# A three-layer interaction kernel: the first rows scaled ahead of W1's split, the first two steps written out, W2's relayout moved to the 32nd gather

## The edit

- VectorE scales tile 0's rows in two parts (columns 0 to 3, then the rest) ahead of W1's split; the first part has a semaphore of its own (`s_xin0`). The first 32 gathers also have their own (`s_gather0`).
- W1 and W2 are cut into five pieces instead of four. W1's pieces are split between the first groups, by ScalarE and VectorE, and TensorE waits for each piece at the group that needs it.
- Steps -1 and 0 are written out on each engine, with groups of layers 0 and 1 interleaved. The turn of layer 1's first output, with what belongs to it, moves into step 1.
- ScalarE issues W2's relayout once 32 gathers have landed, ahead of the first products. W2's splits in step 1 stand at D groups 4 to 8 instead of 3 to 6.

```diff
-        PIECES = [[(0, KT[0])]] + 2 * [[(8, 16), (0, 8), (16, ODD), (ODD, KT[1])]]
-        W_DONE = [1, 5, 9]
+        PIECES = [[(0, KT[0])]] + 2 * [[(8, 16), (0, 8), (16, 24), (24, ODD), (ODD, KT[1])]]
+        W_DONE = [1, 6, 11]
+        PACE = 32
-        W2_AT = {3: 0, 4: 1, 5: 2, 6: 3}
-        W2_NEEDED = {("D", 6): 6, ("P", 4): 7, ("D", 8): 8, ("D", 11): 9}
+        W2_AT = {4: 0, 5: 1, 6: 2, 7: 3, 8: 4}
+        W_NEEDED = [{("P", 0): 1},
+                    {("D", 0): 2, ("P", 2): 3, ("D", 2): 4, ("D", 4): 5, ("D", 5): 6},
+                    {("D", 6): 7, ("P", 4): 8, ("D", 8): 9, ("D", 10): 10, ("D", 11): 11}]
...
 # GpSimd
             for m in range(FIELDS):
-                gather(m)
+                gather(m, s_gather0 if m < PACE else s_gather)
...
-            step(-1, 1, 0)
-            step(0, 0, 0, range(1, 10))
-            step(1, 1, 0, range(10, BEFORE))
+            product(-1, 1, 1)
+            low(-1, 0)
+            low(-1, 1)
+            product(0, 0, 0)
+            product(0, 0, 1)
+            low(0, 0)
+            low(0, 1)
+            for m in range(1, 4):
+                gather(m)
+            product(0, 0, 2)
+            product(0, 0, 3)
+            low(0, 2)
...
+            step(1, 1, 0, range(9, BEFORE))
 # TensorE
-            step(-1)
-            step(0)
+            multiply(-1, "P", 0)
+            multiply(-1, "P", 1)
+            turn(0, 0, -1)
+            multiply(0, "P", 0)
+            multiply(0, "P", 1)
+            multiply(0, "D", 0)
+            multiply(0, "D", 1)
+            multiply(0, "P", 2)
+            multiply(0, "D", 2)
+            multiply(0, "D", 3)
+            turn(0, 1, 0)
+            multiply(0, "D", 4)
+            multiply(0, "D", 5)
+            multiply(0, "P", 3)
 # ScalarE
             split_weights(0, 0)
-            for n in range(len(PIECES[1])):
-                split_weights(1, n)
+            act.wait_ge(s_gather0, 16 * PACE)
             rows_of_weights(act, 2, w2)
             high(-1, "P", 0)
-            step(-1)
-            step(0)
+            high(-1, "P", 1)
+            high(0, "P", 0)
+            split_weights(1, 0)
+            split_weights(1, 1)
+            low_copy(0, 0, -1)
+            take(0, 0)
+            spread(0, 0, -1)
+            high(0, "P", 1)
+            split_weights(1, 2)
+            high(0, "D", 0)
+            split_weights(1, 3)
+            high(0, "D", 1)
+            split_weights(1, 4)
...
 # VectorE
             split_weights(0, [0])
-            split_weights(1, range(len(PIECES[1])))
-            first_scale()
-            dve.wait_ge(s_xin, 2)
+            dve.wait_ge(s_small, 16)
+            dve.wait_ge(s_gather0, 16 * PACE)
+            dve.wait_ge(s_gather, 16 * (FIELDS - PACE))
+            first_scale(0, EARLY, s_xin0)
+            dve.wait_ge(s_xin0, 2)
             lay_out_pairs(0)
             turn(0, EARLY, s_xt0)
             lay_out_pairs(1)
             first_layer0(0, (prod_d[0], prod_d[1]))
+            first_scale(EARLY, DIM, s_xin)
+            first_biases()
+            dve.wait_ge(s_xin, 3)
             turn(EARLY, DIM, s_xt)
             first_layer0(1, (prod_d[2], acc[2]))
+            split_weights(1, [0, 1])
             dve.wait_ge(s_fc, 32)
             evacuate(0, 0)
+            split_weights(1, [2])
             product(0, 0, 0)
             product(0, 0, 1)
-            step(0, 0, [])
+            product(0, 0, 2)
+            low(0, 0)
+            split_weights(1, [3])
+            product(0, 0, 3)
+            low(0, 1)
+            split_weights(1, [4])
...
```

More of the change, by code:

```diff
@@ L82, in step_order @@
 def step_order(i):
[L84 to L87, removed]
+    return [g for g in ORDER if layer_of(*g) in present(i)]
 def p_num(i, k):
@@ L215, in rec_kernel @@
         s_ids_in = sem("ids_loaded")
+        s_xin0 = sem("first_inputs_scaled")
         s_xt0 = sem("first_inputs_turned")
@@ L224, in rec_kernel @@
         s_idx = sem("idx_copied")
+        s_gather0 = sem("first_rows_gathered")
         s_gather = sem("rows_gathered")
@@ L487, in copy_idx, with gather @@
                 waited()
-            def gather(m):
+            def gather(m, done=s_gather):
                 nc.gpsimd.indirect_dma_start(
                     out=raw[:, m * EMB_COLS:(m + 1) * EMB_COLS], out_offset=None, in_=table,
-                    in_offset=bass.IndirectOffsetOnAxis(ap=idx[:, m:m + 1], axis=0)).then_inc(s_gather, 16)
+                    in_offset=bass.IndirectOffsetOnAxis(ap=idx[:, m:m + 1], axis=0)).then_inc(done, 16)
             def scale(tile, reuse):
-                pool.wait_ge(s_gather, tile * (16 * FIELDS) + 16 * FIELDS)
+                pool.wait_ge(s_gather, tile * (16 * FIELDS) + 16 * (FIELDS - PACE))
                 waited()
@@ L572, in _ @@
             for m in range(FIELDS):
-                gather(m)
+                gather(m, s_gather0 if m < PACE else s_gather)
             pool.wait_ge(s_ids, 8)
-            pool.wait_ge(s_gather, 16 * FIELDS)
+            pool.wait_ge(s_gather0, 16 * PACE)
+            pool.wait_ge(s_gather, 16 * (FIELDS - PACE))
             copy_idx(1, 1)
@@ L579, in _ @@
             product(-1, 1, 0)
-            step(-1, 1, 0)
-            step(0, 0, 0, range(1, 10))
-            step(1, 1, 0, range(10, BEFORE))
+            product(-1, 1, 1)
[10 more added lines that the diff above has]
+            low(0, 2)
+            for m in range(4, 7):
+                gather(m)
+            product(1, 1, 0)
+            low(0, 3)
+            for m in range(7, 9):
+                gather(m)
+            step(1, 1, 0, range(9, BEFORE))
             with pool.Fori(0, TILES - 1) as k:
@@ L632, in multiply @@
                     pe.wait_ge((s_hbuf[0], s_hbuf[1], s_dot[2])[layer], c)
[L633 to L636, removed]
+                if isinstance(i, int) and c == 0 and (kind, g) in W_NEEDED[layer]:
+                    pe.wait_ge(s_wlo, W_NEEDED[layer][(kind, g)])
                 for n, t in enumerate(tiles):
@@ L660, in step @@
                         turn(0, i + 1, i)
+                    if (kind, g) == ("D", 1) and isinstance(i, int) and i == 1:
+                        turn(1, 0, 0)
                     if (kind, g) == ("D", 10) and 1 in layers:
                         turn(1, i, i)
[L663 to L666, removed]
             def first_inputs(c, banks):
@@ L812, in step @@
                 layers = present(i)
-                inner = not (isinstance(i, int) and i < 1)
                 p_groups = [g for kind, g in step_order(i) if kind == "P"]
@@ L825, in step @@
                         high(i + 1, kind, 0 if 0 in present(i + 1) else 2)
-                    elif layers == (0,):
-                        high(i + 1, kind, 0)
                     if isinstance(i, int) and i == 1 and kind == "D" and g in W2_AT:
@@ L831, in step @@
                         low_copy(2, i - 2, i - 1)
-                    if (kind, g) == ("D", 3) and 1 in layers and inner:
+                    if (kind, g) == ("D", 0) and isinstance(i, int) and i == 1:
+                        low_copy(1, 0, 0)
+                    if (kind, g) == ("D", 1) and isinstance(i, int) and i == 1:
+                        take(1, 0)
+                    if (kind, g) == ("D", 3) and 1 in layers:
                         spread(1, i - 1, i - 1)
@@ L835, in step @@
                         low_copy(0, i + 1, i)
-                    if (kind, g) == ("P", 3) and layers == (0, 1):
-                        take(0, i + 1)
-                        spread(0, i + 1, i)
                     if (kind, g) == ("D", 6) and 0 in layers:
@@ L850, in step @@
                         dense_weights_high(1)
[L851 to L857, removed]
             def dense_weights_high(n):
@@ L874, in _ @@
             split_weights(0, 0)
-            for n in range(len(PIECES[1])):
-                split_weights(1, n)
+            act.wait_ge(s_gather0, 16 * PACE)
             rows_of_weights(act, 2, w2)
             high(-1, "P", 0)
-            step(-1)
-            step(0)
+            high(-1, "P", 1)
[11 more added lines that the diff above has]
+            split_weights(1, 4)
+            high(0, "P", 2)
+            low_copy(0, 1, 0)
+            high(0, "D", 2)
+            high(0, "D", 3)
+            take(0, 1)
+            high(0, "P", 3)
+            high(0, "D", 4)
+            high(0, "D", 5)
+            spread(0, 1, 0)
+            high(1, "P", 0)
             step(1)
@@ L935, in _, with first_scale, first_biases @@
             nc.vector.memset(xin[:, :, M_ALL:XT_COLS], 0.0).then_inc(s_pad, 1)
-            def first_scale():
-                dve.wait_ge(s_small, 16)
-                dve.wait_ge(s_gather, 16 * FIELDS)
+            def first_scale(a, b, done):
                 rows = raw[:].rearrange("p (m d) -> p d m", d=EMB_COLS)
                 v, more = val[:, 0:FIELDS], M_ALL - FIELDS
[L943 to L946, removed]
```

(28 more changed lines are left out.)

## What the kernel has to compute

```python
inputs = emb[feature_ids] * feature_vals[:, :, None]            # 1024 x 39 x 16
h = inputs
for i in range(3):                                              # Ws[i]: 200 x (39*39, 100*39, 100*39)
    x = jnp.einsum('bhd,bmd->bhmd', h, inputs).reshape(B, -1, 16)
    x = relu(jnp.einsum('bcd,oc->bod', x, Ws[i]) + bs[i][None, :, None])
    if i != 2: h, direct = x[:, :100], x[:, 100:]
    else:      direct = x
    finals.append(direct)
cin = jnp.sum(jnp.concatenate(finals, axis=1), axis=-1)
d = relu(relu(inputs.reshape(B, -1) @ dnn_W0.T + dnn_b0) @ dnn_W1.T + dnn_b1)
out = (jnp.concatenate((cin, d), axis=1) @ fc_W.T + fc_b)[:, 0] + jnp.sum(input_biases, axis=1)
```

## The kernel as it stood

| | before |
|---|---|
| median of 3 runs | 2768.95 us (2767.6 to 2770.64) |
| profiled execution, its own time | 2769.01 us |
| profiled execution, its span | 2767.2 us |
| mean granted TensorE clock | 0.99 |
| PE busy | 2654.6 us (96%) |
| DVE busy | 2275.8 us (82%) |
| POOL busy | 2250.2 us (81%) |
| ACT busy | 1825.3 us (66%) |

### Profiler output for the unedited kernel

One profiled execution on the slowest core, in us unless ns is written; L12 is line 12 of the kernel. 1 busy time (PEld: TensorE's weight loads), 2 busy tenths in 40 slices (PEclk: granted clock), 3 DMA queues, 4 the chain that ended last, 5 costly groups with the idle time before them and its releaser, 6 DMA issues.

```text
span 2767.2 us, 66658 instructions
## 1 busy us (share of the span) xinstructions
PE 2654.6 (96%) x17928; PEld 2645.3 (96%) x17928; DVE 2275.8 (82%) x4580; ACT 1825.3 (66%) x4774; POOL 2250.2 (81%) x1912
## 2 busy tenths in 40 slices
PE   0699999999999999999999999999999999999998
PEld 0599999999999999999999999999999999999997
DVE  2688888888888888888888888888888888888874
ACT  1366666666666667666666766676676666667653
POOL 5788888888888888888888888888888888877753
PEclk9799999999999999999999999999999999999999
DMA  9754554545444454544545454444545445453431
GB/s 163 168 135 113 134 133 119 138 111 143 123 130 126 117 149 112 136 118 126 140 117 138 112 142 124 125 131 117 149 113 135 119 126 141 117 137 112 135 107 28
DMA packets 199913, 349.82 MB, mean 126 GB/s; under 512 B 66631, under 2 KB 118696, under 8 KB 199614
## 3 DMA queue, kind: packets, MB, share of 16 engines
q1 hardware_dynamic: 181758, 339.69, 44.9%
q0 software_dynamic: 10496, 2.88, 2.9%
q10 hardware_dynamic: 7488, 5.80, 0.7%
HBM read 344.29 MB, written 14.17 MB: 130 GB/s over the span
## 4 chain that ended last, share of the span: by engine, by line
PE 94%; SPq 2%; DMA 2%; DVE 1%; issue 1%; POOL 0%; ACT 0%; POOLq 0%; ACTq 0%; DVEq 0%
PE acc L618 61%; PE acc L619 28%; PE acc L642 2%; PE hrep L653 1%; DMA lin<-w 1%; SPq L312 1%; DMA odd<-lin 0%; DVE W L991 0%; PE hrep L719 0%; SPq L302 0%; SPq L317 0%; PE acc L697 0%; PE acc L698 0%; PE acc L699 0%; PE hrep L721 0%
## 5 line engine op out<-in xcount | busy, mean ns | idle before, releaser
L618 PE MATMUL acc<-W,xhi_d 128*128 128x400 f32 x5632 | 1734.0, 367 | 13.7 <-DVE xlo_d L1016 12.4
L619 PE MATMUL acc<-W,xlo_d 128*128 128x200 f32 x5632 | 1436.5, 255 | 0.0
L1016 DVE TENSOR_TENSOR xlo_d<-prod_d,xhi_d 128x512 fp32r<-128x512 f32 (+1 forms) x1536 | 983.2, 640 | 206.7 <-ACT xhi_d L772 202.6
L1008 DVE TENSOR_TENSOR prod_d<-hrep,xrep 128x512 f32<-128x512 f32 (+1 forms) x1536 | 1038.7, 677 | 109.2 <-ACT hrep L808 38.3
L539 POOL TENSOR_TENSOR xlo_p<-prod_p,xhi_p 128x512 fp32r<-128x512 f32 (+1 forms) x768 | 955.1, 1244 | 171.1 <-ACT xhi_p L766 122.7
L619 PEld LDWEIGHTS acc<-W,xlo_d 128*128 128x128 f32 x5632 | 1080.7, 192 | 0.0
L618 PEld LDWEIGHTS acc<-W,xhi_d 128*128 128x128 f32 x5632 | 1061.7, 189 | 15.3 <-DVE xlo_d L1016 13.6
L772 ACT ACTIVATE xhi_d<-prod_d 128x512 fp32r<-128x512 f32 (+1 forms) x1536 | 886.4, 578 | 229.3 <-PE acc L619 220.7
L618 PE MATMUL acc<-W,xhi_p 128*128 128x400 f32 x2944 | 917.2, 363 | 9.5 <-POOL xlo_p L539 9.5
L533 POOL TENSOR_TENSOR prod_p<-hrep_s,xrep 128x512 f32<-128x512 f32 x512 | 668.1, 1305 | 168.7 <-ACT hrep_s L803 121.4
L619 PE MATMUL acc<-W,xlo_p 128*128 128x200 f32 x2944 | 751.9, 255 | 0.0
(11 more groups left out here) (90 smaller groups left out, 925.0 us busy)
## 6 DMA issues: line engine op xcount, KB each, us to landing
xrep<-xs SPq DMA_DIRECT2D x384, 384.0 KB, 3.6
l0x<-xs SPq DMA_DIRECT2D x378, 136.5 KB
xrep<-xs SPq DMA_DIRECT2D x384, 128.0 KB, 3.9
xrep<-xs SPq DMA_DIRECT2D x128, 336.0 KB
xrep<-xs SPq DMA_DIRECT2D x128, 64.0 KB
l0x<-xs SPq DMA_DIRECT2D x378, 19.5 KB
raw<-table,idx POOLq DMA_INDIRECT x328
W<-lin SPq DMA_DIRECT2D x2, 2100.0 KB
```

Of the source, the lines that this page charges most:

```text
L618: pe.matmul(bank[:, 0:2 * OUTS], hi, w, start=first, stop=last, skip_group_check=True)
L619: return pe.matmul(bank[:, 0:OUTS], lo, w[:, 0:OUTS], start=False, stop=last, skip_group_check=True)
L1008: nc.vector.tensor_tensor(to, h, xrep[:, (par + layer - 1) % 2, a:a + count, :], ALU.mult).then_inc(s_prod_d, 1)
L1016: op = nc.vector.tensor_tensor(xlo_d[:, slot, 0:split], bank[:, 0:split], xhi_d[:, slot, 0:split].bitcast(F32), ALU.subtract)
```

## Timing with the edit

Change in run time: -0.22%.

| | after |
|---|---|
| median of 10 runs | 2763.59 us (2756.58 to 2768.07); the kernel before beside it 2769.44 us |
| ratio to before | 0.9978, 95% interval 0.9968 to 0.9987 |
| profiled execution, its own time | 2763.91 us |
| profiled execution, its span | 2762.1 us |
| DVE busy | 2294.7 us (83%), 18.9 us more |

The change takes 5.85 us off by the medians, 0.2%. Single executions of either kernel spread over 7 to 12 us, so single places in the traces are compared too, one trace of each kernel. First the same landmarks in the chain of waits after; columns are start us, us, what.

The account below looks back on a forecast made before the run. TensorE was taken to bound the kernel from about 139 us on, so only the start could gain: 9 us from W2 landing earlier plus 1.5 us from its splits, 10.5 us off 2768.95, gives 2758.5 us, between 2751 and 2764.

Parts of the forecast that it names:

- the forecast 10.5 us: Whole kernel: 9 us from W2 landing earlier plus 1.5 us from the splits, off 2768.95 us, giving 2758.5 us.
- the stated range: Whole kernel's time after the change: between 2751 and 2764 us, around the predicted 2758.5 us.
- The event that was given 0.85: Whole kernel faster by over 0.2%, chance 0.85; within 0.2% had 0.11 and slower 0.04.
- The change is worth what it takes off the start, once.: TensorE bounds the kernel from about 139 us on; the change acts only ahead of that point.
- Scaling about 12 us earlier frees the first products and stores.: Start: first rows scaled at about 60.5 instead of 72.66 us, freeing 12 us for products, layer 0 matmuls, input stores.
- The last rows come one to three us late and W1 at 68 to 74 us, as W2's relayout runs beside them.: Start: W2's relayout starts near 50 instead of 63.67 us, inside W1's load and beside the last gathers.
- W2 lands 9 us earlier.: W2's load, ahead of step 1's splits: lands near 111 instead of 120.27 us, about 9 us earlier.
- The argument from spare DMA time: Ahead of W2, DMA engines had spare time in only two stretches, 9.3 us, so not all 12 us reach the end.
- The splits between products get 1 to 2 us shorter.: After W2 lands: one more D group passes before its first split, five smaller pieces follow; 1 to 2 us off 18.9.
- its unbroken run (18.9 us): Before the change, splits between products take 18.9 us from W2's landing at 120.27 us until TensorE runs without a break.
- Sum: 9 + 1.5 = 10.5 us.: Whole kernel: W2's earlier landing, 9 us, plus shorter splits, 1.5 us, taken off 2768.95 us.
- The strongest way to the other side: the relayout slows gathers and W1, and W1's pieces hold ScalarE and VectorE up in order.: Start: the slowing costs as much as early scaling gains (12 us); kernel at 2770 to 2773 us; slower had chance 0.04.

## Review

### Why the prediction held its direction and missed its size

What made the kernel faster, by a median of 5.85 us (ratio 0.9978, 0.9968 to 0.9987), is the earlier scaling of the first rows: they were complete at 60.1 us and waited for VectorE until 72.7 us, behind W1's split. Moving the scaling alone ahead, with all else as before, gave ratios of 0.9979 and 0.9984 in two batches, 5.6 and 4.5 us; the rest of the change adds nothing to that which is clear of the noise. With the scaling and W2's relayout both moved ahead and W1 still split in one go, the gain was gone but for 1 us (0.9996, 0.9987 to 1.0005).

What kept the whole change from giving the forecast 10.5 us is mainly waiting: VectorE's splits of W2 (low half = W - high half, both operands in SBUF) run beside GpSimd's products and stand still while those run, more often than in the kernel before. With one of the two operands in PSUM instead, the changed kernel took 2756.62 us, ratio 0.9948 (0.9935 to 0.9962); the kernel before with the same exchange took 2767.72 us, 0.9983 (0.9974 to 0.9992).

The measured time, 2763.59 us, lies 0.4 us inside the upper end of the stated range. The event that was given 0.85, a gain of over 0.2%, is met by the median (0.22%) but not by the whole interval (0.13 to 0.32%).

Point by point:

- *The change is worth what it takes off the start, once.* Right. From 139 us on, TensorE's waits add up to 11.0 us before and 12.5 us after; all but one of them, of 1.6 and 2.8 us, lie in the last 270 us.
- *Scaling about 12 us earlier frees the first products and stores.* Right: 60.83 against 72.59 us, and the first matmul with W at 71.82 against 82.13 us.
- *The last rows come one to three us late and W1 at 68 to 74 us, as W2's relayout runs beside them.* The rows were 0.8 us late. W1's landing can't be read in the changed kernel, where ScalarE turns to it only at 74.5 us; with scaling and relayout both early but W1 split in one go it was seen at 68.9 us, against 63.66 before. W1's landing also varies by itself: with the relayout behind it, it came at 62.6 to 70.1 us in five profiles.
- *W2 lands 9 us earlier.* Too much, by about 1 to 2.5 us as far as the traces show. The first part of its load was issued 9.9 us earlier (86.24 against 96.16 us) and the last part 8.2 us earlier (105.55 against 113.78). In the changed kernel the landing itself can't be read, as ScalarE comes to W2 without a pause at 112.87 us, 7.4 us earlier than before; with the operand in PSUM ScalarE did wait for it, until 113.81 us, 6.5 us earlier than before. The argument from spare DMA time had also left out that the DMA share was 0.82 from 110 to 120 us.
- *The splits between products get 1 to 2 us shorter.* This is the step that failed. From ScalarE's first split of W2 to W2's last tile in step 1 it was 28.9 us before and 29.4 us after, 0.5 us longer. The sum took the splits at the length that they have when GpSimd is idle. Five splits were stretched: 4.38, 3.90, 3.82, 4.63 and 2.96 us, where the same shapes take 0.97, 1.82, 1.82, 1.82 and 0.36 us. That is 12.9 us of VectorE's time, 3.4 us of it on a piece of W1, split in step 0 beside GpSimd. Before, the splits lost 3.2 us. With one operand in PSUM the same stretch took 24.4 us in the kernel before and 19.9 us in the changed one: the new order is worth 4.5 us there, and the waiting, with what the clock loses by it, takes 9.5 us in the changed kernel against 4.5 us before. The forecast counted from W2's landing to TensorE's last pause ahead of its unbroken run (18.9 us). By that mark it is 25.2 us after (112.87 to 138.03), but at that pause TensorE has not done the same work in the two kernels.
- *Sum: 9 + 1.5 = 10.5 us.* With the waiting out of both kernels, the last tile of W2 leads by 10.4 us, and the ratios give 9.7 us. This is near the forecast by luck: it is 5.9 us at ScalarE's first split of W2 and 4.5 us from there on, where 9 and 1.5 had been added.
- *The strongest way to the other side: the relayout slows gathers and W1, and W1's pieces hold ScalarE and VectorE up in order.* It did not turn the sign in the change. But a close relative of it is real: with W2's relayout issued only when W1 is there, six of twelve executions of the changed kernel took 2773.8 to 2775.6 us. In the one of them that was profiled, W1 landed 3.7 us later than in the kernel before, and ScalarE was then held by its issues until 82.1 us while products lay ready from 69 us.

The wait can be seen in the trace of the kernel before if one compares lengths: a split of 128x2400 took 4.66 us beside GpSimd (at 129.00 us), against 2.66 us with an operand in PSUM, and one of 64x200 took 1.34 us where another of the same shape took 0.36. It was there to be read ahead of the prediction.

That GpSimd is the cause is shown by the exchange of the operand and by the times of GpSimd's instructions. It is also what the Trainium skill, "SBUF — State Buffer", section "Who interferes with whom", leads one to expect: a VectorE instruction with two inputs in SBUF contends with a GpSimd instruction that reads SBUF. The trace agrees: the splits with both operands in SBUF stretch from 1.82 to between 3.8 and 4.6 us, those with one in PSUM take 1.82 us. By the Trainium skill, "SBUF — State Buffer", section "SBUF: two separate sides", whichever of the two starts first holds the shared ports until its instruction ends. The trace differs in one point, and the measurement decides: the split that was begun at 114.45 us waited for the GpSimd instruction under way and also for the next one, which started at 115.39 and ran until 116.65 us.

What stays open is how the 5 us divide that the exchange gave the kernel before by W2's last tile: 3.2 us of waiting were seen, and its start happened to be 1.0 us earlier (first matmul with W at 81.11 against 82.13 us). Open too is what TensorE's half clock at the start costs. The granted clock of the stretches adds up to 37.6 us at half the full clock before 155 us in the kernel before and 44.4 us in the changed one, 20.5 and 30.7 us with the operand in PSUM; no run held this apart from the waiting.

### What to carry to other kernels

Before splitting work into pieces and weaving it into a pipeline, ask what runs on the partner engine at the new place: a VectorE instruction with both operands in SBUF had its 1.82 us beside an idle GpSimd and 3.8 to 4.6 us beside a busy one. Put such work where GpSimd waits anyhow, as the kernel before did with W1 (three splits in 6.18 us, none of them stretched), or, where it can't be moved, have one operand in PSUM. And count the issues of transfers as work of the engine that issues them: issue them where that engine has nothing ready to do.

### What the runs showed of the hardware

- A VectorE instruction with two operands in SBUF, begun while GpSimd ran, was held until GpSimd's instructions that followed each other without a gap were through (114.45 to 116.65 us, two of them), and then took its own length. GpSimd's next gather waited in its turn: 2.40 us instead of 0.99. The compared instruction with one operand in PSUM neither waited nor held the gather up. The other way round, a GpSimd product begun 0.5 us behind such a split took 2.48 us instead of 1.3 (122.34 us in the kernel before).
- Eight issues of the same relayout (3 MB) took ScalarE 7.3 us behind W1's load in the kernel before (63.67 to 71.00 us, DMA share 0.08 from 60 to 65 us), 17.0 us beside W1's load in the changed kernel (51.25 to 68.26), and 14.7 us beside the first stores and block loads, with the relayout issued once W1 was there (67.37 to 82.10). One single issue took 6.9 us. ScalarE started none of the instructions behind the issues in program order until the last was out. The same kernel took 2762.0 to 2769.0 us in six executions and 2773.8 to 2775.6 us in six others; in the profiled one, which was long, W1 landed 3.7 us later than in the kernel before. A long execution of the kernel with the early scaling alone had the same two marks, W1 at 70.08 us and 14.7 us of issues.
- The granted clock was 0.50 in all of 75 to 90 us of the changed kernel, behind 15 us in which TensorE was busy for 6.9 us. It stood at 1.00 up to 100 us with the scaling and the relayout early and W1 split in one go, where TensorE was hardly busier: 5.88 us in 80 to 90 us, against 5.41 us.
